# Folding the norm into transposed weights elementwise, and sharing the head sums between two engines

## What was changed

The host passes the query, key and value weights transposed, with the summed dimension along the free axis, as one array, so that the norm's scale and shift vary along the free axis. The fold becomes elementwise: POOL multiplies by the shift (`bias_weights`, step `4gw-5`), DVE multiplies by the scale, sums the shifted weights over the free axis and subtracts the first column (`scale_weights`, `weight_sums`, `less_weights`, step `4gw-4`), and POOL writes the bias column (`weight_biases`, step `4gw-3`). The products of `fold_1`, ACT's copies of them and POOL's `fold_matrix` are gone. The weights of a pair come in one transfer instead of four. The bias vectors, the switch weights and the expert weights come transposed from the host as well: the transposes of the rows at the start and of the experts at the end are gone, and the high and low parts of the expert weights are taken in steps 10 to 13 from SBUF instead of at the end from PSUM. The head sums start one step earlier, and those of the even steps are on DVE.

```diff
-            def fold_1(gw, normed):
-                pe.wait_ge(fold_ready, gw + 1)
-                pe.wait_ge(ld_w, 80 * (gw + 1))
...
-                for k in range(3):
-                    mm = pe.matmul(XB[:, k * P:(k + 1) * P], w_raw[:, k, :], fold_t[:, :], start=True, stop=True)
-                mm.then_inc(w1_ready, 1)
...
-            def copy_fold_1(gw):
-                act.wait_ge(w1_ready, gw + 1)
-                act.copy(w_til[:, :, :], XB[:, 0:3 * P].rearrange("p (k d) -> p k d", k=3)).then_inc(w1_copied, 1)
...
+            def scale_weights(gw):
+
+                dve.wait_ge(ld_w, 48 * (gw + 1))
+                at_least(dve, w2_ready, gw)
+                dve.tensor_tensor(w_til[:, :, :], w_raw[:, 0:3, :], ln[:, 0:1, :].to_broadcast([P, 3, P]),
+                                  ALU.mult).then_inc(w_scaled, 1)
+
+            def less_weights(gw):
+                dve.wait_ge(w_scaled, gw + 1)
+                dve.tensor_tensor(w_til[:, :, 1:P], w_til[:, :, 1:P], w_til[:, :, 0:1].to_broadcast([P, 3, P - 1]),
+                                  ALU.subtract).then_inc(w_less, 1)
+
+            def weight_sums(gw):
+                dve.wait_ge(w_ln_ready, gw + 1)
+                dve.tensor_reduce(bias3[:, :], w_ln[:, :, :], AX.X, ALU.add).then_inc(bias3_ready, 1)
...
+                if 10 <= n < 14: experts_low(n - 10)
+                if pair_of(n, 4) is not None: scale_weights(pair_of(n, 4))
                 if is_unit(nxt): t_low(nxt)
                 if n < 0: embed(n + B)
                 if has_norm(nxt4): z_stats(nxt4)
                 if has_norm(nxt2): rows_low(nxt2)
+                if pair_of(n, 4) is not None: weight_sums(pair_of(n, 4))
                 if has_norm(nxt4): z_moments(nxt4)
+                if pair_of(n, 4) is not None: less_weights(pair_of(n, 4))
...
+                if NU - 3 * B <= n + 1 < NU and n % 2 == 0:
+                    head_sum(dve, (n + 1 - NU) // B + 3, (n + 1) % B)
...
-            def fold_matrix(gw):
...
+            def bias_weights(gw):
+                pool.wait_ge(ld_w, 48 * (gw + 1))
+                at_least(pool, bias3_ready, gw)
+                pool.tensor_tensor(w_ln[:, :, :], w_raw[:, 0:3, :], ln[:, 1:2, :].to_broadcast([P, 3, P]),
+                                   ALU.mult).then_inc(w_ln_ready, 1)
...
-                if NU - 3 * B <= n < NU:
-                    head_sum((n - NU) // B + 3, n % B)
+                if NU - 3 * B <= n + 1 < NU and n % 2:
+                    head_sum(pool, (n + 1 - NU) // B + 3, (n + 1) % B)
...
+                if 10 <= n < 14: experts_high(n - 10)
-            def turn_experts(q):
...
-            pe.transpose(TB[:, 0:ROW_END], rows[:, :], K[0:ROW_END, C_ID:C_ID + ROW_END]).then_inc(cols_turned, 1)
```

More of the change, by code:

```diff
@@ L64 @@
 TURNS = [(0, "y"), (1, "y"), (2, "y"), (0, "x3"), (3, "y"), (1, "x3"), (2, "x3"), (3, "x3")]
-ROW_BQ, ROW_BK, ROW_BV, ROW_LNB, ROW_LNS, ROW_EB, ROW_SW, ROW_END = 0, 16, 32, 48, 64, 80, 96, 112
-C_ID, C_IOTA, C_DIV, C_FOLD, C_TRI, C_END = 0, 128, 145, 209, 337, 465
+ROW_SW, ROW_END = 48, 64
+C_ID, C_IOTA, C_DIV, C_TRI, C_END = 0, 128, 145, 209, 337
 def shape_constants():
@@ L75, in shape_constants @@
     c[:, C_ID:C_ID + P] = np.eye(P)
[L76 to L79, removed]
     c[:, C_TRI:C_TRI + P] = np.triu(np.ones((P, P)))
@@ L85, in shape_constants, with tower @@
     return c
-def tower(nc, ids, times, mask, type_emb, Wq, bq, Wk, bk, Wv, bv, Wo, bo, ln_scale, ln_bias,
-          final_scale, final_bias, switch_w, switch_b, expert_w, expert_b, const, out):
+def tower(nc, ids, times, mask, type_emb, weights, biases, bo, norms,
+          final_scale, final_bias, switch_w, switch_first, switch_b, expert_w, expert_first, expert_b, const, out):
     with ExitStack() as ctx:
@@ L105, in tower @@
         OB = [t[:, 0:258].rearrange("p (c d) -> p c d", c=2) for t in bank[6:8]]
-        EW = [XB, XB, bank[2], bank[3]]
         EMB = [bank[i] for i in (1, 2, 6, 7)]
@@ L116, in tower @@
         ones = sb("ones", [P, P], BF16)
-        rows = sb("rows", [ROW_END, P])
         time_rows = sb("time_rows", [NT, P])
@@ L122, in tower @@
         cols = sb("cols", [P, ROW_END])
+        sw_first = sb("sw_first", [P, E])
         mask_i = sb("mask_i", [NT, P], I32)
@@ L129, in tower @@
         fin_b = sb("fin_b", [P, P])
-        sw_b = sb("sw_b", [P, 1])
         half = sb("half", [P, NC])
@@ L140, in tower @@
         bo_row = sb("bo_row", [1, P])
-        fold_t = sb("fold_t", [P, P])
-        lncol = sb("lncol", [P, 2])
+        ln = sb("ln", [P, 2, P])
+        w_ln = sb("w_ln", [P, 3, P])
         bias3 = sb("bias3", [P, 3])
@@ L177, in tower @@
         turns = h1[:, NT // 2:NT, :].rearrange("p j (a i) -> p (j a) i", a=2)
+        ew_first = h1[:, :, :]
         x3 = sb("x3", [P, NT, P])
@@ L213, in tower @@
         mask_rows_ready, times_turned, times_ready = map(sem, "mask_rows_ready times_turned times_ready".split())
-        rows_ready, cols_turned, cols_ready = map(sem, "rows_ready cols_turned cols_ready".split())
+        sw_less, sw_ready = map(sem, "sw_less sw_ready".split())
         onehot_ready, emb_ready, angle_ready, turns_ready, wave_ready = map(
@@ L219, in tower @@
         x_copied = [sem(f"x_copied{b}") for b in range(B)]
-        lncol_ready, fold_ready, w1_ready, w1_copied = map(sem, "lncol_ready fold_ready w1_ready w1_copied".split())
-        bias3_ready, w_til_ready, w2_ready, g_ready = map(
-            sem, "bias3_ready w_til_ready w2_ready g_ready".split())
+        summed = [sem(f"summed{b}") for b in range(B)]
+        w_scaled, w_ln_ready, w_less, bias3_ready = map(sem, "w_scaled w_ln_ready w_less bias3_ready".split())
+        w_til_ready, w2_ready, g_ready = map(sem, "w_til_ready w2_ready g_ready".split())
         wvo_copied, wvo_biased, wvo_ready = map(sem, "wvo_copied wvo_biased wvo_ready".split())
@@ L233, in tower @@
         tsum_ready, out_ready, rsum_ready, x_updated = map(sem, "tsum_ready out_ready rsum_ready x_updated".split())
-        ew_sub, ew_folded, ew_turned, ew_high, ew_ready = map(sem, "ew_sub ew_folded ew_turned ew_high ew_ready".split())
+        ld_first, ew_sub, ew_biased, ew_high, ew_ready = map(sem, "ld_first ew_sub ew_biased ew_high ew_ready".split())
         shift_ready, rows_normal = sem("shift_ready"), sem("rows_normal")
-        summed, square_ready, turned, turned_copied = map(sem, "summed square_ready turned turned_copied".split())
+        square_ready, turned, turned_copied = map(sem, "square_ready turned turned_copied".split())
         tail_sc, tail_exp, tail_av, h1_ready, x3_0_ready = map(sem, "tail_sc tail_exp tail_av h1_ready x3_0_ready".split())
@@ L286, in encode_turns, with head_sum @@
             after(eng.tensor_scalar(k, k, BIG, None, ALU.subtract))
+        def head_sum(eng, k, b):
+            h = (3, 1, 2)[k]
+            eng.wait_ge(x_updated, NU - (4 - k) * B + b + 1)
+            if k:
+                eng.wait_ge(summed[b], k)
+            eng.tensor_tensor(h0[:, b, :], h0[:, b, :] if k else X[:, 0, b, :], X[:, h, b, :], ALU.add).then_inc(summed[b], 1)
         block = ctx.enter_context(nc.Block())
@@ L293, in _ @@
             sp.dma_start(mask_i[:, :], mask.rearrange("b (c p) -> (b c) p", p=P)).then_inc(ld_times, 16)
[L294 to L298, removed]
+            sp.dma_start(cols[:, 0:ROW_SW], biases).then_inc(ld_rows, 16)
+            sp.dma_start(cols[:, ROW_SW:ROW_END], switch_w).then_inc(ld_rows, 16)
+            sp.dma_start(sw_first[:, :], switch_first.unsqueeze(0).to_broadcast([P, E])).then_inc(ld_rows, 16)
             def load_pair(gw):
@@ L302, in load_pair @@
                 i = (gw % H) * L + gw // H
-                for k, w in enumerate((Wq, Wk, Wv, Wo)):
-                    v = w.rearrange("h l a b -> (h l) a b")
-                    sp.dma_start(w_raw[:, k, :], v[i, :, :]).then_inc(ld_w, 16)
+                sp.dma_start(w_raw[:, :, :], weights[gw, :, :, :]).then_inc(ld_w, 16)
+                sp.dma_start(ln[:, :, :], norms[gw:gw + 1, :, :].to_broadcast([P, 2, P])).then_inc(ld_w, 16)
                 sp.dma_start(bo_row[:, :], bo.rearrange("h l d -> (h l) d")[i:i + 1, :]).then_inc(ld_w, 16)
@@ L309, in _ @@
             load_pair(0)
-            sp.dma_start(ew[:, :, :], expert_w.rearrange("e f d -> f e d")).then_inc(ld_tail, 16)
+            sp.dma_start(ew[:, :, :], expert_w).then_inc(ld_tail, 16)
             sp.dma_start(fin_s[:, :], final_scale.unsqueeze(0).to_broadcast([P, P])).then_inc(ld_tail, 16)
@@ L315, in _ @@
                 sp.dma_start(X[:, 1:H, b, :], X[:, 0:1, b, :].to_broadcast([P, H - 1, S])).then_inc(x_copied[b], 16)
-            for gw in range(1, NG):
+            sp.wait_ge(sw_less, 1)
+            sp.wait_ge(wave_ready, B)
+            sp.dma_start(cols[0:1, ROW_SW:ROW_END], switch_b.unsqueeze(0)).then_inc(sw_ready, 16)
+            sp.dma_start(ew_first, expert_first.unsqueeze(0).to_broadcast([P, E, P])).then_inc(ld_first, 16)
+            for gw in range(1, 4):
```

(101 more changed lines are left out.)

6 lines of the change are left out of this document (removed).

## What the kernel has to compute

```python
x = time_encoding(event_times) + type_emb[event_types]        # the same input for each of 4 heads
for l in range(4):                                            # heads run side by side (vmap)
    xn = layernorm(x, g[l], b[l])
    q, k, v = xn @ wq[l] + bq[l], xn @ wk[l] + bk[l], xn @ wv[l] + bv[l]
    a = softmax(where(mask == 0, -1e9, q @ k.T / sqrt(128)))
    x = x + (a @ v) @ wo[l] + bo[l]
h = layernorm(heads.mean(0), final_scale, final_bias)
h = h + self_attention(layernorm(h))                          # softmax(y @ y.T) @ y
h = h + switch_ffn(layernorm(h))                              # 16 experts of 128x128, top 1, capacity 153
```

## Where the time went without the edit

| | before |
|---|---|
| time, median of 3 runs | 732.86 us (731.78 to 733.76) |
| the profiled execution, its time and its span | 731.37 us, 729.6 us |
| PE busy | 691.4 us (95%), 3703 instructions |
| DVE busy | 577.7 us (79%), 1917 instructions |
| ACT busy | 564.8 us (77%), 1107 instructions |
| POOL busy | 493.5 us (68%), 643 instructions |
| chain that ended last, by engine | PE 80%, POOL 10%, DVE 5%, ACT 2%, issue 2% |

### Profiler output for the unedited kernel

One profiled execution on the slowest core, in us unless ns is written; L12 is line 12 of the kernel. 1 busy time (PEld: TensorE's weight loads), 2 busy tenths in 40 slices (PEclk: granted clock), 3 DMA queues, 4 the chain that ended last, 5 costly groups with the idle time before them and its releaser, 6 DMA issues.

```text
span 729.6 us, 12756 instructions
## 1 busy us (share of the span) xinstructions
PE 691.4 (95%) x3703; PEld 560.0 (77%) x3707; DVE 577.7 (79%) x1917; ACT 564.8 (77%) x1107; POOL 493.5 (68%) x643
## 2 busy tenths in 40 slices
PE   3689999999999999999999999999999997699998
PEld 2468888888888888888888888888878785467886
DVE  7875555568888888888888888888888876766896
ACT  2467777689999999999999989899888874357652
POOL 3356776687888888888888887878999977311000
PEclk9999999999999999999999999999999998699999
DMA  6310000000000000000000000000000000000000
GB/s 185 113 59 16 0 16 1 16 1 15 1 16 1 16 1 15 1 15 2 15 1 17 1 15 5 12 8 9 4 12 1 1 1 0 2 0 2 14 23 22
DMA packets 14741, 12.04 MB, mean 17 GB/s; under 512 B 1648, under 2 KB 12464, under 8 KB 14512
## 3 DMA queue, kind: packets, MB, share of 16 engines
q1 hardware_dynamic: 14432, 10.71, 4.8%
q10 hardware_dynamic: 240, 0.52, 0.2%
HBM read 7.02 MB, written 1.05 MB: 11 GB/s over the span
## 4 chain that ended last, share of the span: by engine, by line
PE 80%; POOL 10%; DVE 5%; ACT 2%; issue 2%; DMA 0%; SPq 0%; DVEq 0%; POOLq 0%; ACTq 0%
PE bank L401 7%; PE bank L370 7%; PE bank L391 7%; PE bank L389 7%; PE bank L390 7%; PE bank L403 7%; PE bank L402 7%; PE bank L410 7%; POOL pl L1197 4%; PE bank L350 3%; PE bank L568 2%; PE bank L359 2%; PE bank L569 2%; PE bank L570 2%; PE bank L361 2%
## 5 line engine op out<-in xcount | busy, mean ns | idle before, releaser
L1197 POOL TENSOR_TENSOR pl<-prob,ph 128x512 fp32r<-128x512 f32 x256 | 328.9, 1298 | 64.2 <-ACT ph L658 64.0
L858 DVE CUSTOM_DVE_ANT_0 bank<-bank,key_mask 128x512 f32<-128x512 f32 x256 | 172.3, 714 | 67.4 <-PE bank L370 67.0
L651 ACT ACTIVATE prob<-bank,key_bias 128x512 f32<-128x512 f32 x256 | 175.9, 687 | 63.0 <-PE bank L391 56.5
L658 ACT CAST ph<-prob 128x512 fp32r<-128x512 f32 x256 | 157.2, 615 | 0.0
L401 PE MATMUL bank<-ph,rh 128*128 128x512 f32 x256 | 111.9, 437 | 4.5 <-POOL pl L1197 4.5
L389 PE MATMUL bank<-th,zh 128*128 128x512 f32 x256 | 105.1, 410 | 0.0
L403 PE MATMUL bank<-pl,rh 128*128 128x512 f32 x256 | 101.4, 396 | 0.0
L402 PE MATMUL bank<-ph,rl 128*128 128x512 f32 x256 | 101.0, 394 | 0.0
L391 PE MATMUL bank<-th,zl 128*128 128x512 f32 x256 | 100.9, 394 | 0.0
L390 PE MATMUL bank<-tl,zh 128*128 128x512 f32 x256 | 100.5, 393 | 0.0
L370 PE MATMUL bank<-zh,th 128*128 128x512 f32 x256 | 91.6, 400 | 2.5 <-DVE mcol L858 1.6
(11 more groups left out here) (173 smaller groups left out, 1290.9 us busy)
## 6 DMA issues: line engine op xcount, KB each, us to landing
X<-X SPq DMA_DIRECT2D x4, 768.0 KB, 3.8
zT<-in_mask_BS_i SPq DMA_DIRECT2D x1, 1024.0 KB, 5.0
w_raw<-in_L_tok_Wq SPq DMA_DIRECT2D x16, 64.0 KB
w_raw<-in_L_tok_Wk SPq DMA_DIRECT2D x16, 64.0 KB
w_raw<-in_L_tok_Wv SPq DMA_DIRECT2D x16, 64.0 KB
w_raw<-in_L_tok_Wo SPq DMA_DIRECT2D x16, 64.0 KB
out_h<-acc_out SPq DMA_DIRECT2D x16, 64.0 KB, 1.5
x<-in_x ACTq DMA_DIRECT2D x1, 256.0 KB, 3.5
```

The costliest lines, as they stand in the source:

```text
L651: act.activation(prob[kc][:, :], SC[kc % 2][:, :], ACT.Exp, bias=key_bias[:, u % B * NC + kc:u % B * NC + kc + 1]).then_inc(exp_done, 1)
L658: act.copy(ph[kc][:, :], prob[kc][:, :]).then_inc(ph_ready, 1)
L858: dve.tensor_tensor_reduce(out=sa, in0=sa, in1=key_mask[:, u % B, :], scale=1.0, scalar=-3e38, op0=ALU.add, op1=ALU.max, accum_out=mcol[:, ...
L1197: pool.tensor_tensor(pl[kc][:, :], prob[kc][:, :], ph[kc][:, :].bitcast(F32), ALU.subtract).then_inc(pl_ready, 1)
```

## Measured

Run time went up by 1.3%.

The changed kernel takes 742.28 us (median of 6 runs, 740.63 to 743.61), the kernel before 732.97 us (6 runs, 731.78 to 733.76) beside it. The ratio is 1.013, with a 95% interval of 1.0114 to 1.0147. The prediction was 720 us, and its range ended at 727.5. The profiled execution of after took 743.18 us (span 741.4) and that of before 731.37 us (span 729.6), so the two traces stand 11.8 us apart and the medians 9.3.

A forecast was written before the change was run, and what follows sets the result against it. The prediction took TensorE to bound the kernel in the 64 steps. Gains of 5 (steps), 2.5 (start), 3.5 (head sums, drain) and 2 us (expert parts) made 13: 732.9 - 13 = 720 us, 8 times in 10 between 713 and 727.5.

The forecast's parts named there:

- The expert parts: Tail of DVE behind the steps: two low parts of 0.67 us leave, with their transposes, a gain of 2 us.
- DVE's work in the pairs: In the 64 steps: three DVE operations, 1.5 us a pair, leave 0.35 of 0.67 us: 5 us gained, not 10.
- the slack at the first maximum and at the third rough product: Next step: DVE idles only 0.53 us, so maxima come about 1.0 us later; TensorE's third rough product waits a little.
- the late moments of the norm: Through POOL and ACT to the transposes of z: with the last maximum, can stall TensorE 0.3 to 0.6 us.
- The start: At the start slow-clock products of 1.65 us, transposed rows and ACT's copies go, against 1.5 us DVE work: 2.5 us gained.
- Head sums and drain: Where POOL leads the chain, head sums of 1.69 us halve; one of 1.25 us in the drain goes: 3.5 us gained.
- the 5 of the sum: Gain in the steps from 15 pairs' removed fold products, keeping 0.35 of 0.67 us each: 5 us.
- The prediction's way to a slower kernel: In each of 15 pairs DVE passes 1.5 us to TensorE and delays norms: 22 us lost against 18 gained, near 737.
- The chance of 0.04 for a slower kernel: Whole kernel: chance 0.04 of being slower by over 0.3%, against 0.93 for faster by over 0.3%.

## Review

### Why the prediction was wrong

It forecast 720 us, 13 us below the kernel before; measured were 742.28 us, 9.3 above it. **The main cause is two pieces of work that the change put in an earlier place and that the sum did not price at all: the second pair's weights are needed before their load is issued, and the expert parts stand in front of a tight wait on DVE.** With the load issued earlier the kernel took 735.29 us, with the expert parts back in their place 735.12 us, and with both 728.71 us, 4.3 below the kernel before. So they cost 13.6 us together, more than the whole loss of 9.3. The other 8.7 us between 13 and 4.3 are terms of the sum that were too large, told below. A unit's mark is in what follows the start of its products with `mcol`, of which each step has one group.

**The load (missed, +8.2 us in one step).** The prediction looked at durations and never asked when each operand is there. The products of the old fold met the second pair's weights in step 1, at 49.5 us; the new product by the shift stands on POOL two steps earlier, while the load is still issued at 39.3 us, behind the copies of `X`, and lands at 45.65 us. POOL idled 13.1 us, and since each engine takes its work in order, the next norm, the exponentials and TensorE (6.31 us) stood behind it. TensorE's granted clock was 0.50, 1.2 GHz, for about 8 us behind that idle time, in which 14 products stood 0.43 us apart instead of 0.23; that is about the rest of the price. Issued ahead of the copies, the load cost little: the step took 8.92 us instead of 17.45, and 10.3 to 10.7 us in the traces of three runs with other moves besides, in which the granted clock dipped there (0.64 to 0.79 in a window of 4 us).

**The expert parts (foreseen as a gain of 2 us, in truth +6.2 us where they went and about 1 us gained where they left).** The prediction counted two low parts of 0.67 us out of the part behind the steps and gave their new place no price. There each took 1.37 us, since POOL's `pl` ran beside it (with the parts back in their old place the three without `pl` beside them took 0.65 to 0.69 us), just ahead of the low part of t, for which the next projection waits. Each step grew by over 0.9 us, and one by 3.4, in which DVE's product by the scale was delayed as well and the clock fell. Where they left, the part behind the last unit's mark took 129.39 us, and 129.24 before, but that part can be compared only at like clocks. With 13.7 us of it at half clock it took 127.6 us with the parts moved out and 128.4 and 128.5 with them back in place; with 20.5 us at half clock, 129.4 and 129.5 with them moved out and 130.5 with them back. So moving them gained about 0.8 to 1.1 us there (these runs differ in other moves as well). Why the time at half clock varied was not tried. The transposes that are gone gave 0.4 us in the step before that mark, 8.30 us instead of 8.74.

**DVE's work in the pairs (0.35 us kept of 0.67, in truth 0.06).** The step that failed is the choice of the wait. The prediction measured the slack at the first maximum and at the third rough product, and feared the late moments of the norm; in mid-kernel all of them came in time. The tight wait is one it did not name: the projection for the next unit may only overwrite its bank when DVE has read the low part of t from it, and before the change it started 0.24 us behind the product ahead of it, with almost nothing to spare. The product by the scale (0.55 us) stands ahead of that low part, and the gap became 0.63 us: 0.39 of the 0.67 us. Another 0.14 us went in the step ahead (8.89 us for 8.75), in which DVE's cast `rh` takes 1.13 us beside POOL's product by the shift, 0.43 before. But the place alone is not the cause: with the product by the scale moved behind the low part, the kernel took 743.14 us. Now the norm's moments came late through POOL and ACT, the second wait that the prediction had named, and the projection of the next step waited for them. With nearly all of DVE's part of the fold left out, the kernel with the early load and the expert parts back took 725.85 us, 2.9 less. That is half of what was expected, and the rest of the 6.0 us of removed products stays open in part. The three operations were also mis-sized a little: 1.60 us in mid-kernel (0.55 + 0.54 + 0.51) and 1.84 us on average, not 1.5 us.

**The start (2.5 us, in truth 0.1).** The removed products and copies were on the chain before, at 15.35 us of the trace. After the change the chain there runs through DVE nearly without a break up to 23 us, with its own three operations of the fold, and unit 0's mark moved from 35.31 to 35.18 us. The removed products took 1.65 us under a granted clock of 1.00 (window from 14 to 16 us), so that no row shows a slow clock there.

**Head sums and drain (3.5 us, in truth none in the steps and at most 0.8 in the drain).** The nine steps from unit 53 to 62, in which most head sums stand, took 83.55 us before and 83.56 us after, although the products of two pairs are gone there as well. POOL still leads the chain in places, at 1.70 us a sum (two in place of six), and its product by the shift (1.03 us) and DVE's fold stand in the same steps. The sum of 1.25 us in the drain left the chain. With 17 us at half clock the part behind the last unit's mark took 129.24 us before and 128.47 us with the load early and the expert parts back; the transposes that are gone share in these 0.8 us.

**What held.** The removed products are worth 0.70 us each where DVE has room: in steps 5 and 9 the step fell from 8.96 to 8.26 us, and so did step 13 with the expert parts back in their old place. That is 2.1 us, and with the 0.6 us of the nine full pairs 2.7 in place of the 5 of the sum. The prediction's way to a slower kernel, DVE passing its work on to TensorE in every pair (737 us), happened only so far as to eat the gain. The chance of 0.04 for a slower kernel was far too low, because several pieces moved and just one was checked against its neighbours.

### What to carry to other kernels

When work moves to an earlier step or another engine, ask for each operand when its transfer is issued and what stands ahead of that issue, not only how long the work takes. This full in-order pipeline had one wait with almost no slack ( the reuse of a bank that another engine reads); find it before the change by the gap between two neighbouring instructions, since a slack is in no list of waits. Between 50 and 530 us the projection never waited for the low part of t before; after the change it waited for it in each pair from 190 us on, mostly 0.23 us. Work that leaves the bottleneck engine is gained only where the engine that takes it has idle time in that very step: the same fold gave 0.70 us in the early steps and 0.06 us in the full ones.

### What the runs showed of the hardware

- **DVE and POOL block each other.** `el`, with both inputs in SBUF, took 1.37 us four times out of four in steps 10 to 13. It started 0.47 us into POOL's `pl` and ended 0.55 us behind its end (138.84 against 138.29 us). With the expert parts back in their old place it still read from SBUF, and took 0.65 to 0.69 us the three times that no `pl` ran beside it. The product by the scale took 0.55 us as a rule, and 1.62 us where `pl` had started 0.14 us before it. The other way round, POOL's `veps`, mostly 0.20 us, took 0.56 us when it began 0.16 us into `el`. A cast with one SBUF input, `rh`, took 1.13 us beside POOL's product by the shift and 0.42 us without it. The Trainium skill, "SBUF — State Buffer", section "Who interferes with whom", says that a DVE instruction with two SBUF inputs contends with a GpSimd instruction that reads SBUF, and that the second one to issue waits for all of the first. The trace agrees, with the numbers above.
- **A stall costs twice.** TensorE's granted clock fell to 0.50 within an idle time of 6.31 us, and about 1 us behind one of 2.22 us. It stayed there for about 8 and 3.5 us of products, 0.43 us apart instead of 0.23. With DVE's product by the scale moved behind the low part of t, the wait of 2.22 us was 0.68 us, the granted clock stayed at 1.00, and the step took 9.23 instead of 12.36 us: 1.5 us less waiting saved 3.1 us, of which the next step took back 0.5 (10.59 us for 10.10).
